# First block rearranged, and the kv state read by two row tiles

### What does this kernel compute?

```python
xn = layernorm(x)
h_in = rmsnorm(xn, norm1_w)
q, k, v = heads(h_in @ wq), heads(h_in @ wk), heads(h_in @ wv)
o_pre = h_in @ w_og
i_pre, f_pre = soft_cap(h_in @ w_ig + b_ig), soft_cap(h_in @ w_fg + b_fg)
Fcum = cumsum(log_sigmoid(f_pre))
Dmat = where(causal, Fcum[:, None] - Fcum[None, :] + i_pre[None, :], -inf)
m = max(Dmat, -1)
C = (q @ k.T) / sqrt(32) * exp(Dmat - m)
h = (C / maximum(abs(sum(C, -1)), exp(-m))) @ v
h_out = sigmoid(o_pre) * rmsnorm(h, per head) * mh_w
x1 = xn + h_out @ w_out
h2 = rmsnorm(x1, norm2_w)
attn = x1 + (silu(h2 @ w_gate) * (h2 @ w_up)) @ w_down
ghost = (silu(xn @ lut[gate_idx].T) * (xn @ lut[up_idx].T)) @ lut[down_idx].T
out = x + attn + ghost
```

### Which lines change?

At the start, the four row tiles of x are loaded over two queues, the 1 MB of the second block's x and the mh weights are asked for behind the first attention weights, and the first transposes write four banks in place of two. Within the first block, GpSimd makes the low half of the output weights after the second unit's step in place of before the first, and the maxima one unit earlier. At its rear, the copy of the second block's rows is a DMA in place of four VectorE copies; the gates' cumulative sum, the norms, the transposes and projections stand in another order. In every unit, the state is read by two matmuls of 64 rows and 130 columns, one for two heads each, into two banks, and VectorE multiplies it in two halves, of which the state update waits for the first. The four value products stand packed in the first 260 columns of their bank. The diff, with one line of context:

```diff
@@ -296,2 +296,3 @@
         ld_const = sem("ld_const")
+        ld_mh = sem("ld_mh")
         ld_gu = [sem(f"ld_gu{i}") for i in range(2)]
@@ -303,3 +304,3 @@
         st_dn = [sem(f"st_dn{i}") for i in range(2)]
-        vec_copy = sem("vec_copy")
+        ld_copy = sem("ld_copy")
         ld_xt = [sem(f"ld_xt{i}") for i in range(2)]
@@ -363,3 +364,3 @@
         vec_o = Steps(sem("vec_o"), NB, ["done"])
-        vec_unit = FirstAhead(sem("vec_unit"), UNITS, ["masked", "weights", "before", "heads", "update", "state"], 1)
+        vec_unit = FirstAhead(sem("vec_unit"), UNITS, ["masked", "weights", "half", "before", "heads", "update", "state"], 1)
         vec_norm = Steps(sem("vec_norm"), NB, ["size", "floor", "inverse", "divided", "squares", "sums", "mean", "scaled", "gated"])
@@ -470,3 +471,3 @@
         def xt_bank(at, i):
-            return AB[i % 2] if here(at, PRE) else ACC[2 + i % 2] if here(at, FIRST) else (B, A, GB, UB)[i]
+            return ACC[2 + i % 2] if here(at, FIRST) else (B, A, GB, UB)[i]
 
@@ -516,3 +517,5 @@
                 sp.sem_inc(ld_dn[z], 16 * NM // 2)
-            for dst, src in ((n1[:], norm1), (lt[:], lut), (n2[:], norm2), (gb[:], b_gates), (mhb[:], mh_w)):
+            for i in (2, 3):
+                sp.dma_start(XN[0][:, i, :], x[i * P:(i + 1) * P, :]).then_inc(ld_first[i], 16)
+            for dst, src in ((n1[:], norm1), (lt[:], lut), (n2[:], norm2), (gb[:], b_gates)):
                 sp.dma_start(dst, src).then_inc(ld_const, 16)
@@ -592,2 +595,4 @@
                 load_w(kind)
+            sp.dma_start(mhb[:], mh_w).then_inc(ld_mh, 16)
+            sp.dma_start(xn_first, rows_of(x, TOK)).then_inc(ld_x[1], 16)
             sp.wait_ge(vec_w, 2 * KT)
@@ -601,2 +606,4 @@
             store_xt(1, XH[1])
+            wait(sp, vec_norm, FIRST, NB - 1, "gated")
+            sp.dma_start(XN[1][:], xn_first).then_inc(ld_copy, 16)
             sp.wait_ge(st_vo, 64)
@@ -818,6 +825,10 @@
                     wait(pe, vec_unit, at, u - 2, "state")
-                pe.matmul(pick(at, u, B, ACC[1])[:, 0:HG * VS], qkT_of(at)[:, 0, g, toks(j)], kv[:, g, :, :], start=True, stop=True)
+                for r in range(2):
+                    r0, r1_ = r * P // 2, (r + 1) * P // 2
+                    dst = pick(at, u, A, ACC[0])[:, HG * VS:HG * VS + 2 * VS] if r else pick(at, u, B, ACC[1])[:, 0:2 * VS]
+                    pe.matmul(dst, qkT_of(at)[r0:r1_, 0, g, toks(j)], kv[r0:r1_, g, 2 * r:2 * r + 2, :],
+                              start=True, stop=True, tile_position=(r0, 0))
                 for h in range(HG):
                     c = (j * H + g * HG + h) * VS
-                    mm = pe.matmul(pick(at, u, A, ACC[0])[:, h * P:h * P + VS], pick(at, u, ct, ct2)[:, h, :], va_(at)[:, c:c + VS], start=True, stop=True)
+                    mm = pe.matmul(pick(at, u, A, ACC[0])[:, h * VS:(h + 1) * VS], pick(at, u, ct, ct2)[:, h, :], va_(at)[:, c:c + VS], start=True, stop=True)
                 mm.then_inc(pe_unit.sem, 1)
@@ -826,3 +837,3 @@
                 j, g = u // G, u % G
-                wait(pe, vec_unit, at, u, "before")
+                wait(pe, vec_unit, at, u, "half")
                 wait(pe, pool_vw, at, u)
@@ -875,3 +886,5 @@
                 wait(pe, vec_ln, at, 0, f"xn{i}")
-                if here(at, PRE) or here(at, FIRST):
+                if here(at, PRE):
+                    pass
+                elif here(at, FIRST):
                     if i >= 2:
@@ -1061,4 +1074,4 @@
             proj(SECOND, 6)
-            proj(SECOND, 7)
             gate_rows(SECOND)
+            proj(SECOND, 7)
             ho_T(FIRST, NB - 1)
@@ -1067,7 +1080,9 @@
                 out_proj(FIRST, i)
+            h2_T(FIRST, 0)
+            h2_T(FIRST, 1)
             proj(SECOND, 9)
-            for i in range(NB):
-                h2_T(FIRST, i)
-            factors(SECOND)
+            h2_T(FIRST, 2)
+            h2_T(FIRST, 3)
             proj(SECOND, 10)
+            factors(SECOND)
             proj(SECOND, 11)
@@ -1116,3 +1131,3 @@
             def gates_hi():
-                act.wait_ge(ld_const, 16 * 5)
+                act.wait_ge(ld_const, 16 * 4)
                 act.wait_ge(ld_wg, 16)
@@ -1200,5 +1215,4 @@
 
-            for i in range(NB):
+            for i in (0, 1):
                 act.dma_start(XN[0][:, i, :], x[i * P:(i + 1) * P, :]).then_inc(ld_first[i], 16)
-            act.dma_start(xn_first, x[TOK:2 * TOK, :].rearrange("(i p) n -> p i n", p=P)).then_inc(ld_x[1], 16)
             gates_hi()
@@ -1366,4 +1380,4 @@
                 v(at, 2)
-                v(at, 3)
                 gate_rows(at)
+                v(at, 3)
                 ho_T(FIRST, NB - 1)
@@ -1371,3 +1385,3 @@
                 o(at, 0)
-                act.wait_ge(vec_copy, NB)
+                act.wait_ge(ld_copy, 16)
                 for part in (0, 1):
@@ -1375,4 +1389,5 @@
                 exps(at)
-                o(at, 1)
                 for i in range(NB):
+                    if i == 2:
+                        o(at, 1)
                     wait(act, vec_h2S, FIRST, i, "scaled")
@@ -1502,3 +1517,3 @@
             ln_stats(PRE, XN[0], 0, 16)
-            dve.wait_ge(ld_const, 16 * 5)
+            dve.wait_ge(ld_const, 16 * 4)
             gates_lo()
@@ -1512,6 +1527,11 @@
 
-            for i in range(NB):
-                x_T(PRE, i)
-                weights_lo(0, [i])
+            x_T(PRE, 0)
+            weights_lo(0, [0])
+            x_T(PRE, 1)
+            weights_lo(0, [1])
+            x_T(PRE, 2)
+            x_T(PRE, 3)
+            weights_lo(0, [2, 3])
             dve.wait_ge(pool_const, POOL_CONSTS)
+            dve.wait_ge(ld_mh, 16)
             n = 0
@@ -1636,3 +1656,3 @@
 
-            def gate_maxima(at):
+            def gate_sum(at):
                 g_, sp_, a_, rw = rows(at)
@@ -1641,2 +1661,5 @@
                 row(at, "cum", dve.tensor_tensor_scan(g_, one[:].to_broadcast([H, TOK]), sp_, gcar[:], ALU.mult, ALU.add))
+
+            def gate_maxima(at):
+                g_, sp_, a_, rw = rows(at)
                 wait(dve, vec_rows, at, 0, "cum")
@@ -1647,2 +1670,4 @@
                 row(at, "a_lo", dve.tensor_tensor(AL[96:96 + H, :], a_, ah(at).bitcast(f32), ALU.subtract))
+                if here(at, SECOND):
+                    ho_T(FIRST, NB - 1)
                 row(at, "max", dve.tensor_tensor_scan(mx[:, 1:], a_, a_, mx[:, 0:1], ALU.max, ALU.max))
@@ -1690,2 +1715,3 @@
                     dve.wait_ge(st_mlp[1 - at[1]], at[0] * 16)
+                gate_sum(at)
                 gate_maxima(at)
@@ -1740,7 +1766,9 @@
                     wait(dve, vec_unit, at, u - 1, "state")
-                dve.tensor_tensor(tt[:, :, :], pick(at, u, B, ACC[1])[:, 0:HG * VS].rearrange("p (h n) -> p h n", h=HG),
-                                  factor(j, 0, g * HG, HG, VS), ALU.mult).then_inc(vec_unit.sem, 1)
+                for r in range(2):
+                    src = pick(at, u, A, ACC[0])[:, HG * VS:HG * VS + 2 * VS] if r else pick(at, u, B, ACC[1])[:, 0:2 * VS]
+                    dve.tensor_tensor(tt[:, 2 * r:2 * r + 2, :], src.rearrange("p (h n) -> p h n", h=2),
+                                      factor(j, 0, g * HG + 2 * r, 2, VS), ALU.mult).then_inc(vec_unit.sem, 1)
                 wait(dve, vec_unit, at, u, "before")
                 dve.tensor_tensor(hr[:, g * HG:(g + 1) * HG, :],
-                                  pick(at, u, A, ACC[0])[:].rearrange("p (h n) -> p h n", h=HG)[:, :, 0:VS],
+                                  pick(at, u, A, ACC[0])[:, 0:HG * VS].rearrange("p (h n) -> p h n", h=HG),
                                   tt[:, :, :], ALU.add).then_inc(vec_unit.sem, 1)
@@ -1823,7 +1851,4 @@
                 ho_T(at, NB - 2)
+                gate_sum(SECOND)
                 norm_2(at, NB - 1)
-                wait(dve, vec_norm, at, NB - 1, "gated")
-                for i in range(NB):
-                    dve.tensor_copy(XN[1][:, i, :], xn_first[:, i, :]).then_inc(vec_copy, 1)
-                ho_T(at, NB - 1)
                 gate_maxima(SECOND)
@@ -1831,6 +1856,9 @@
                 gate_factors(SECOND)
-                for i in range(1, NB):
-                    x1_(at, i)
-                for i in range(NB):
-                    h2_(at, i)
+                x1_(at, 1)
+                h2_(at, 0)
+                x1_(at, 2)
+                h2_(at, 1)
+                x1_(at, 3)
+                h2_(at, 2)
+                h2_(at, 3)
                 h2_scale(at, 0)
@@ -1860,3 +1888,3 @@
                             if here(at, SECOND):
-                                dve.wait_ge(vec_copy, NB)
+                                dve.wait_ge(ld_copy, 16)
                             x1_(at, 0)
@@ -2078,8 +2106,5 @@
                 mx_(at, 0)
-                out_weights_lo()
-                pool.wait_ge(pool_w, 2)
-                pool.memset(va_second[:].rearrange("p (n d) -> p n d", d=VS)[:, :, DV:VS], 1.0).then_inc(pool_ones, 1)
```

(18 more changed lines are left out.)

### Where does the old version spend its time?

How to read it: one execution, slowest core, us unless ns; L and a number is a source line. 1 busy time by engine, 2 the same in 40 slices (tenths; PEclk the granted TensorE clock), 3 DMA queues, 4 the chain that set the end, 5 groups by cost and what they waited for, 6 DMA issues and landing times. The chain is left out here.

```text
span 2490.2 us, 33084 instructions
## 1 busy us (share of the span) xinstructions
PE 2423.3 (97%) x11376; PEld 1953.2 (78%) x11376; DVE 1256.1 (50%) x2209; ACT 914.7 (37%) x1683; POOL 611.2 (25%) x499
## 2 busy tenths in 40 slices
PE   7889999999999999999999999999999999999999
PEld 5577787787777777777778777888888888888887
DVE  6577545674674667467466657743221222222222
ACT  4433234445454444545344554554111111111111
POOL 2336432221321232132123213222111111111111
PEclk9989999999999999999999999999999999999999
DMA  5035573474456347345534734676768767867865
GB/s 197 12 123 202 212 287 106 161 244 159 147 204 224 119 167 252 140 159 197 213 136 165 260 142 141 219 267 227 270 240 286 273 240 271 286 238 256 287 218 203
DMA packets 115370, 507.29 MB, mean 204 GB/s; under 512 B 11105, under 2 KB 11105, under 8 KB 80129
## 3 DMA queue, kind: packets, MB, share of 16 engines
q1 hardware_dynamic: 109056, 493.84, 56.1%
q10 hardware_dynamic: 6144, 11.27, 1.4%
HBM read 417.39 MB, written 87.69 MB: 203 GB/s over the span
## 5 line engine op out<-in xcount | busy, mean ns | idle before, releaser
L740 PE MATMUL up_bank<-act_hi,gud 128*128 128x512 f32 x1728 | 591.9, 403 | 0.0
L740 PE MATMUL gate_bank<-act_hi,gud 128*128 128x512 f32 x1728 | 574.8, 393 | 2.7 <-DVE th L1562 2.7
L2042 POOL TENSOR_TENSOR hidden_lo<-hm,hidden_hi 128x512 fp32r<-128x512 f32 x216 | 282.0, 1306 | 1137.6 <-ACT hidden_hi L1111 1137.6
L931 PE MATMUL acc<-gud,hidden_hi 128*128 128x512 f32 x1728 | 437.3, 395 | 0.9 <-ACT hidden_hi L1111 0.9
L1562 DVE SCALAR_TENSOR_TENSOR th<-th,gate_bank 128x512 f32<-128x512 f32 x216 | 147.9, 685 | 515.9 <-ACT th L1106 515.8
L1111 ACT ACTIVATE hidden_hi<-hm 128x512 fp32r<-128x512 f32 x216 | 135.9, 629 | 694.9 <-PE acc L934 683.5
L740 PEld LDWEIGHTS up_bank<-act_hi,gud 128*128 128x128 f32 x1728 | 324.6, 188 | 81.1 <-issue 13.5
L740 PEld LDWEIGHTS gate_bank<-act_hi,gud 128*128 128x128 f32 x1728 | 324.4, 188 | 75.1 <-DVE th L1562 4.6
L931 PEld LDWEIGHTS acc<-gud,hidden_hi 128*128 128x128 f32 x1728 | 320.0, 189 | 68.2 <-issue 4.0
L740 PE MATMUL up_bank<-act_lo,gud 128*128 128x512 f32 x864 | 337.8, 391 | 0.0
L740 PE MATMUL gate_bank<-act_lo,gud 128*128 128x512 f32 x864 | 336.8, 390 | 0.0
(11 more groups left out here) (327 smaller groups left out, 2984.8 us busy)
## 6 DMA issues: line engine op xcount, KB each, us to landing
gud<-mlp_parts SPq DMA_DIRECT2D x112, 1024.0 KB, 5.0
gud<-ghost_parts SPq DMA_DIRECT2D x88, 1024.0 KB, 5.5
gud<-mlp_parts SPq DMA_DIRECT2D x112, 512.0 KB, 4.0
gud<-ghost_parts SPq DMA_DIRECT2D x88, 512.0 KB, 4.7
ghost_parts<-look_w SPq DMA_DIRECT2D x35, 512.0 KB, 3.7
mlp_parts<-gud SPq DMA_DIRECT2D x16, 1024.0 KB, 3.9
vo_w_hi<-vo_parts SPq DMA_DIRECT2D x13, 1024.0 KB, 7.1
vo_w_lo<-vo_parts SPq DMA_DIRECT2D x13, 1024.0 KB, 10.1
```

Of the source, the lines that this page charges most:

```text
L740: mm = pe.matmul(dst, l[a], r[c], start=first and k == 0 and n == 0, stop=last and k == len(lhs) - 1 and n == 2)
L931: pe.matmul(ACC[i][:], HH[0][:, toks(i)], W3[:, z, 2, n, :], start=t == 0 and n == 0, stop=False)
L2042: pool.tensor_tensor(HH[1][:], hm[:], HH[0][:].bitcast(f32), ALU.subtract).then_inc(of.low.sem, 1)
```

### How fast was the old version?

| | us |
|---|---|
| three runs | 2490.59, 2495.02, 2497.69 |
| profiled execution, its own time | 2492.32 |
| its span | 2490.2 |
| TensorE matmuls busy | 2423.3 (97%) |
| TensorE weight loads busy | 1953.2 (78%) |
| VectorE busy | 1256.1 (50%) |
| ScalarE busy | 914.7 (37%) |
| GpSimd busy | 611.2 (25%) |
| mean granted TensorE clock | 0.993 of full speed |

### What happened to the run time?

New time over old: 0.9977, so close to no change.

The kernel takes 2488.70 us (median of 17 runs, 2482.91 to 2493.38); the kernel before, 2494.54 us (17 runs, 2490.59 to 2497.97). The ratio is 0.9977, 95% interval 0.997 to 0.9985: 5.8 us faster.

A forecast was written before the change was run, and what follows sets the result against it. TensorE, busy 97% of the span, was taken to bound the kernel. Start 3, first block's units 3, rear 4 and all 64 units 3 summed to 13 us off 2495, so 2482 us, range 2467 to 2491.

The forecast's parts named there:

- Four full-width loads take 4 x 0.11 = 0.44 us, so nothing is won there: State read, every unit: four row-tile weight loads expected to take 0.44 us, as the two passes before; no gain counted.
- the sentence on the slower side: Strongest way to end slower: four loads and changed tile shape cost 0.25 us more per unit, 16 over 64, giving 2498.
- The waits of the state update: All 64 units: half of VectorE's product frees the bank about 0.2 us sooner where the wait shows; 3 us in all.
- The start: Start of first block: four banks end a 2.0 us transpose wait, gate weights and normalised rows come sooner; 3 us for both.
- The first block's units: First block's units: of 4.3 us waiting for GpSimd's broadcast maxima, 3 us go, as the weight halves now come after.
- The rear: First block's rear: 3.6 us wait for VectorE's late normalised rows; 4 us gained, including the slower matmuls behind that gap.
- The three terms of the first block: Gains forecast in the first block: start 3 us, its units 3 us, rear 4 us.
- The term of 3 us for the units: All 64 units: 3 us gained from shorter state-update waits for VectorE's product, with nothing won on the state read itself.

### Why was the prediction wrong in size?

The forecast was 13 us off, 2482 us, with a range of 2467 to 2491. Measured were 5.8 us off, 2488.7 us: the side was right, the time inside the range, the size less than half.

**The main cause of the measured outcome:** two parts work against each other. The rearranged first block gains 14.9 us (2480.08 us with it alone, 2494.93 before; 12 to 19 by the interval), and the units with row tiles give 8.6 us back (2488.70 against 2480.08). The row tiles cost because TensorE goes into and out of the 64-row shape once in each of 64 units: 0.182 us longer per unit, 64 x 0.182 = 11.6 us, less some 2 us of waits that the halved product saves on balance, is 9.6 us. Put into the kernel before alone, they made it 9.5 us slower, with a granted clock no lower (0.992 against 0.991). With the same two banks and halves but full-row matmuls the kernel took 2478.65 us, 10 us less than with row tiles. The Trainium skill, TensorEngine Tiling (Array Packing), Key Properties, says that changing the tiling mode drains TensorE; the trace agrees, with the row tiles' first load starting 0.32 us after the start of the last full matmul where a full-row load started together with it.

**"Four full-width loads take 4 x 0.11 = 0.44 us, so nothing is won there": this step failed,** twice over. It priced the loads one behind another, and under way they are not. With the read done twice, a pair of tiles followed the next every 0.11 us, so that the two tiles do load and multiply side by side. The Trainium skill, TensorEngine Tiling (Array Packing), Key Properties, says that different tiles can do so in parallel; the trace agrees. And the sum put the way into the shape and out of it at nothing, although the sentence on the slower side had named "the change of tile shape" and a net cost of 0.25 us a unit; 0.18 were measured. The read did take 0.42 us, near the 0.44 of this step, but by luck: two pairs at 0.11 us would have needed 0.22, and the other 0.2 belongs to the ways in and out. With 0.09 us ahead of the read and 0.10 behind the first value product they cost some 0.39 us, and 0.21 came back. Four full-row loads took 0.44 us and cost nothing, since the two longer passes before had taken 0.44 too. Whether the price is set by the load that does not start ahead or by TensorE emptying itself, these runs do not separate.

**The waits of the state update, forecast 3 us: the sum was near, its parts were not.** TensorE waited 9.1 us for VectorE's product before and 6.2 after, 2.9 less. Before:

```profile
PE bank_b L830 <- DVE tt L1741: 7.0, 13, 0.6
PE acc L830 <- DVE tt L1741: 2.1, 4, 0.5
```

After:

```profile
PE bank_b L841 <- DVE tt L1769: 4.7, 11, 0.5
PE acc L841 <- DVE tt L1769: 1.5, 4, 0.4
```

One wait fell by 0.13 us (0.52 to 0.39) and not by the 0.2 forecast, since half the product took VectorE 0.29 us and the whole 0.43. The two halves take 0.57 us added up, and what comes behind them is later: TensorE's waits for VectorE's sum of the heads rose from 1.0 us to 2.6, of which the halves account for 1.1 (1.5 with the rearrangement alone). With the row tiles alone in the kernel before, the waits for the product fell by 2.9 us, those for the sum rose by 0.7 and those for the scaled transposes by 0.6, and those for the normalised heads fell by 0.5, which leaves about 2 us. The forecast had also counted the 2.6 us of five waits as the first block's; one of the five is the second block's.

**The start, forecast 3 us: too small.** TensorE reached the first unit 5.8 us sooner. The first transposes came at 10.2 us in place of 14.1, since the gate weights were there at 6.7 us and not at 10.6, and the 2.0 us wait for a bank went.

**The first block's units, forecast 3 us: too small.** In the kernel with the rearrangement alone the lead grew from 5.5 us at the first unit (65.65 to 60.19) to 11.9 at the last, 6.4 us. The 4.3 us wait for the maxima is gone whole. The trace shows where the rest can come from: the granted clock over these units was 0.91 before and 0.96 with the rearrangement alone, worth up to 3.3 us by estimate (0.09 x 61.3 less 0.04 x 54.9). The sum had no term for that. Which edit gave it was not tried, and that fewer waits keep the clock up is likely but not shown.

**The rear, forecast 4 us: failed.** With the rearrangement alone it gave 0.2 us by the trace. The forecast took the one 3.6 us wait of before to vanish, and the slower matmuls behind it. These did go: the granted clock was 0.50 for 3.4 us behind the wait, and full there afterwards, worth at most half of 3.4 us. But the wait was replaced by four of 1.8, 1.2, 0.9 and 0.7 us: TensorE now asks for VectorE's normalised rows earlier and in more places, and they still come from one chain of VectorE, which in the changed kernel runs from 136.2 to 149.8 us with a single gap of 0.3 us. The reordering moved the wait, and did not shorten that chain enough.

The three terms of the first block were 10 us in the sum, and the traces show 12.05 us up to the second block's first unit (5.5, 6.4 and 0.2). That the total is near is luck: two terms were half of what came, and the third did not come. The medians give 14.9 us; in the two traced executions 9.8 us were left at the end (2490.2 against 2480.4 us), so 3 to 5 us of the 14.9 are not placed; the granted clock, which differs between executions, may hold them. The term of 3 us for the units turned into 8.6 us the other way. Had the row tiles been free, as forecast, the kernel would have come out near 2478 us (2480.08 less 2); with the halves kept on full rows 2478.65 were measured.

### What carries over to other kernels?

Before a few short matmuls are given another tile shape, look at what stands on either side of them. Going into another shape and out of it amid full-row matmuls cost more here than two tiles side by side could save on a read of 0.44 us, 0.18 us a unit in sum; with more work inside one stay in the shape it could turn, as each further pair cost only 0.11 us where full rows take 0.22. By estimate four pairs in one stay break even (4 x 0.11 against 0.39); no run compared them. The halves and the second bank did no harm without the row tiles (2478.65 us against 2480.08, a difference within the scatter): if the operand is zero outside its block, full rows give the same halves. And when a wait goes by reordering, ask which chain of the other engine it stood for: if that chain is not shorter, the wait comes back at the next place that reads it.

### What did the runs show of the hardware that was not expected?

- A weight load that follows matmuls of another row shape did not start ahead: it came 0.32 us after the start of the last 512-column matmul, where between equal shapes it started with it. At the way out it came with its own matmul, where before it was 0.21 us ahead.
- Two 64-row tiles ran side by side, loads included: 0.11 us for a pair of 130-column passes, where full rows took 0.11 us for each such pass (0.44 us for four). The first step in and the last step out took 0.21.
- Busy time misled: TensorE's weight loads were busy 12.6 us less (1953.2 to 1940.6) in a kernel whose units had become longer. 9.5 us of it lie in the loads of the state read (23.8 to 19.5) and of the value products (68.0 to 62.8): the loads of two tiles lie side by side and count once, and the gaps between shapes count as no load.
- A product of 128 rows by 130 columns took VectorE 0.29 us, and one of 260 columns 0.43: halving the columns saved a third of the time.
